# Attention block on eight cores: the low parts of batch 0's q on GpSimd, and the order of batch 0's last steps

**Profiler page.** The page is one execution under the profiler, slowest core; times in us unless marked ns, Lnnn a source line. Parts: engine busy times, 40 slices in busy tenths (PEclk is TensorE's granted clock), DMA queues, the critical chain, the costliest instruction groups (busy, mean ns, idle before and its releaser), DMA issues.

```text
span 362.2 us, 9534 instructions; the slowest of 8 cores (358.7 to 362.2 us)
## 1 busy us (share of the span) xinstructions
PE 337.0 (93%) x3729; PEld 285.3 (79%) x3729; DVE 288.5 (80%) x662; ACT 315.6 (87%) x563; POOL 298.5 (82%) x255
## 2 busy tenths in 40 slices
PE   6653999999899999999999999999999999999995
PEld 2322898888788787888888787888788788898994
DVE  3996588888878888898888889898878887877511
ACT  2676699999999999999999999999999999979723
POOL 3365698999989998999999999999999899969701
PEclk9895899999999999999999999999999999999999
DMA  6547563858559474736748483748747350413031
GB/s 159 205 74 196 111 172 36 149 134 124 178 78 227 76 137 118 164 124 117 191 75 232 72 152 108 146 141 117 189 76 175 60 133 2 98 35 57 6 61 58
DMA packets 29134, 43.12 MB, mean 119 GB/s; under 512 B 3232, under 2 KB 21024, under 8 KB 29088
## 3 DMA queue, kind: packets, MB, share of 16 engines
q0 software_dynamic: 4320, 15.73, 27.9%
q1 hardware_dynamic: 24624, 26.68, 25.5%
q10 hardware_dynamic: 144, 0.09, 0.2%
HBM read 16.40 MB, written 26.08 MB: 117 GB/s over the span
## 4 chain that ended last, share of the span: by engine, by line
PE 75%; DMA 11%; DVE 6%; SPq 5%; issue 2%; ACT 0%; POOL 0%; DVEq 0%; POOLq 0%
PE zpsums L391 24%; PE energy L360 13%; PE zpsums L387 8%; PE zpsums L389 8%; PE zpsums L388 8%; DMA q_sta<-q_kept 7%; SPq L313 5%; DMA q_kept<-q_parts 3%; PE bank_a L454 3%; DVE energy L584 2%; PE bank_a L446 2%; PE bank_a L448 1%; PE bank_a L447 1%; PE bank_b L438 1%; PE bank_b L437 1%
## 5 line engine op out<-in xcount | busy, mean ns | idle before, releaser
L584 DVE TENSOR_SCALAR_CACHE_REDUCE energy<-energy,nbeta 128x1024 f32<-128x1024 f32 x126 | 161.6, 1283 | 27.6 <-PE energy L360 27.6
L998 POOL TENSOR_TENSOR prob_pair<-wide,prob_pair 128x1024 bf16<-128x1024 f32 x75 | 159.5, 2135 | 11.9 <-ACT prob_pair L816 9.1
L387 PE MATMUL zpsums<-ut_hi,prob_pair 128*128 128x129 f16 x595 | 108.9, 222 | 2.4 <-issue 2.3
L391 PEld LDWEIGHTS zpsums<-ut,prob 128*128 128x128 f32 x762 | 101.1, 192 | 9.9
L391 PE MATMUL zpsums<-ut,prob 128*128 128x129 f32 x762 | 109.0, 279 | 0.0
L388 PE MATMUL zpsums<-ut_lo,prob_pair 128*128 128x129 bf16 x595 | 108.9, 219 | 0.0
L389 PE MATMUL zpsums<-ut_hi,prob_pair 128*128 128x129 f16 x595 | 108.9, 220 | 0.0
L804 ACT ACTIVATE wide<-energy,nbias_up 128x1024 f32<-128x1024 f32 x75 | 83.7, 1116 | 9.5 <-DVE nbias_up L589 8.1
L360 PE MATMUL energy<-q_mov,q_sta 128*128 128x512 f16 x252 | 76.4, 387 | 12.8 <-DMA q_sta<-q_kept 9.2
L816 ACT ACTIVATE prob_pair<-wide 128x1024 f16<-128x1024 f32 x60 | 63.7, 1062 | 0.1
L387 PEld LDWEIGHTS zpsums<-ut_hi,prob_pair 128*128 128x128 f16 x595 | 57.9, 97 | 5.6 <-issue 3.8
(11 more groups left out here) (169 smaller groups left out, 516.1 us busy)
## 6 DMA issues: line engine op xcount, KB each, us to landing
x_sb<-in_x SPq DMA_DIRECT2D x15, 512.0 KB, 5.7
out_y<-x_sb SPq DMA_DIRECT2D x15, 512.0 KB, 6.5
out_y<-hid POOLq DMA_DIRECT2D x15, 512.0 KB, 5.5
out_y<-act_t POOLq DMA_DIRECT2D x15, 512.0 KB, 6.0
q_mov<-q_kept SPq DMA_DIRECT2D x60, 64.0 KB, 4.0
q_sta<-q_kept SPq DMA_DIRECT2D x60, 64.0 KB, 3.6
q_kept<-q_parts SPq DMA_DIRECT2D x15, 128.0 KB, 2.2
x_sb<-in_x SPq DMA_DIRECT2D x2, 256.0 KB, 3.9
```

What stands on the lines that cost most here:

```text
L387: pe.matmul(z, hi, ut_hi[:, b % 2, n, :], start=(n == first), stop=False)
L391: mm = pe.matmul(z, prob_f32(b, n)[:, cols], ut[:, b % 2, n, :], start=(n == first), stop=(n == last))
L584: lowest = dve.tensor_scalar(e_block(b, k)[:, :], e_block(b, k)[:, :], nbeta[:, :], None, ALU.mult, ALU.min, accum_out=nbias[:, k:k + 1])
L998: pool.tensor_tensor(prob_lo(b, n), wide[:, n, :], prob_hi(b, n), ALU.subtract).then_inc(pool_lo_done, 1)
```

**Timings so far.**

| what | value |
|---|---|
| time, median of 3 runs | 363.65 us (363.51 to 364.67) |
| profiled execution, its own time | 363.94 us |
| span of its slowest core (core 7) | 362.2 us |
| spans of the eight cores | 358.7 to 362.2 us |
| PE busy | 337.0 us (93%) |
| DVE busy | 288.5 us (80%) |
| ACT busy | 315.6 us (87%) |
| POOL busy | 298.5 us (82%) |
| DMA | 43.12 MB, mean 119 GB/s |

**Computes.**

```python
def _layernorm(x, axis=-1, eps=1e-05):
    m = jnp.mean(x, axis=axis, keepdims=True)
    v = jnp.var(x, axis=axis, keepdims=True)
    return (x - m) / jnp.sqrt(v + eps)

# x (128, 128, 1024), adj (128, 128), wq (32, 128), all f32; wv = wt = adj
h = jnp.maximum(_layernorm(x, axis=-1), 0.0)
x_q = jnp.einsum('dc,bcn->bnd', wq, h)
x_k = jnp.einsum('dc,bcn->bdn', wq, h)
energy = jnp.einsum('bnd,bdm->bnm', x_q, x_k)
attn = jax.nn.softmax(energy, axis=-1)
attn = attn / (EPS + attn.sum(axis=1, keepdims=True))
x_v = jnp.einsum('dc,bcn->bdn', wv, h) + bv[None, :, None]
x_r = jnp.einsum('bdn,bnm->bdm', x_v, attn)
t = jnp.einsum('dc,bcn->bdn', wt, h - x_r) + bt[None, :, None]
t = (t - bn_mean[None, :, None]) * jax.lax.rsqrt(bn_var + BN_EPS)[None, :, None]
t = t * gamma[None, :, None] + beta[None, :, None]
return x + h + jax.nn.relu(t)
```

**Modification.** VectorE no longer writes `q_sta` of batch 0 in place; it makes only `q_mov`, and GpSimd copies the low parts from groups 2 and 3 of `q_mov` into groups 1 and 3 of `q_sta` (`low_sta`), a column half at a time, with a semaphore of its own (`sta_done`). One mask column falls away, and `split_done` counts two fewer. The split of batch 1's q goes ahead of the row minimum of block 3. The last row minimum of batch 0 goes ahead of batch 2's statistics, and the second `invert_rowsum` of batch 0 goes ahead of batch 3's. On GpSimd the order becomes: the two copies, batch 1's normalization, two more copies, `g_lo`, the addition of batch 0's `hid` to the output, and only then batch 1's `hid_lo`; the second `scale_u` of batch 0 goes ahead of batch 1's addition.

```diff
@@ -153,8 +154,8 @@
         t_scale = sb("t_scale", [P, 1])
 
         wv_sb, wq_sb, wt_sb = first_sb[:, 0:C], first_sb[:, C:C + D], more_sb
-        mask_mov, mask_sta, var_p, gamma_p, bt_p, mean_p, beta_p, bv_p = (
-            first_sb[:, C + D + i:C + D + i + 1] for i in range(8))
+        mask_mov, var_p, gamma_p, bt_p, mean_p, beta_p, bv_p = (
+            first_sb[:, C + D + i:C + D + i + 1] for i in range(7))
 
         max_rows, max_all = bank_b[0:2, 0:P], bank_b[:, P:P + 2]
 
@@ -184,6 +185,7 @@
         row_done = sem("row_done")
         nbias_done = sem("nbias_done")
         mov_done = sem("mov_done")
+        sta_done = sem("sta_done")
         split_done = sem("split_done")
         inv_done = sem("inv_done")
         down_done = sem("down_done")
@@ -301,7 +303,7 @@
 
             def move_q(b):
                 kept = q_kept[b % 2]
-                sp.wait_ge(split_done, b + 2)
+                sp.wait_ge(split_done, b)
                 if b >= 3:
                     sp.wait_ge(q_moved, 8 * 16 * (b - 2))
                 sp.dma_start(kept.rearrange("j d a n -> (j d) a n"), q_parts[:, b % 2, :, :]).then_inc(q_stored, 16)
@@ -350,9 +352,10 @@
                 if b and k == 0:
                     pe.wait_ge(q_moved, 8 * 16 * b)
                 elif k == 0:
-                    pe.wait_ge(mov_done, 1)
+                    pe.wait_ge(mov_done, 2)
+                    pe.wait_ge(sta_done, 2)
                 elif b == 0 and k == HB:
-                    pe.wait_ge(split_done, 2)
+                    pe.wait_ge(sta_done, 4)
                 if b or k >= 3:
 
                     pe.wait_ge(prob_done, T * b + k - (1 if b else 2))
@@ -421,12 +424,12 @@
             def project_u(b, g):
 
                 if b == 0 and g == 0:
-                    pe.wait_ge(split_done, 1)
+                    pe.wait_ge(mov_done, 1)
                     pe.wait_ge(g_low_done, 1)
                 elif g:
                     pe.wait_ge(u_raw_done, 2 * b + 1)
                 elif has(b + 1):
-                    pe.wait_ge(split_done, b + 3)
+                    pe.wait_ge(split_done, b + 1)
                 else:
                     pe.wait_ge(u_raw_done, 2 * b)
                 s = b % SLOTS
@@ -462,7 +465,7 @@
                 elif b:
                     pe.wait_ge(relu_done, 2 * b)
                 else:
-                    pe.wait_ge(split_done, 3)
+                    pe.wait_ge(split_done, 1)
                 wt_hidden(b, halves(g), bank_a[:, :])
                 add_zt(b, range(g * HB, (g + 1) * HB), bank_a[:, :])
 
@@ -643,18 +646,11 @@
                 dve.wait_ge(limit_step, 3)
                 dve.reciprocal(kappa[:, :], u_pow2[:, :].bitcast(F32)).then_inc(limit_step, 1)
 
-            def split_first_q(g, mov=True, sta=True):
-
-
+            def split_first_q(g):
                 bank, half = bank_a if g else bank_b, halves(g)
-                high = q_sta[:, 0, half]
                 dve.wait_ge(qhi_done, g + 1)
-                if mov:
-                    ins = dve.scalar_tensor_tensor(q_mov[:, 0, half], high, mask_mov, bank[:, :], ALU.mult, ALU.add)
-                    if g == 1:
-                        ins.then_inc(mov_done, 1)
-                if sta:
-                    dve.scalar_tensor_tensor(high, high, mask_sta, bank[:, :], ALU.mult, ALU.add).then_inc(split_done, 1)
+                dve.scalar_tensor_tensor(q_mov[:, 0, half], q_sta[:, 0, half], mask_mov, bank[:, :], ALU.mult,
+                                         ALU.add).then_inc(mov_done, 1)
 
             def split_q(b):
                 dve.wait_ge(qhi_done, b + 2)
@@ -722,30 +718,30 @@
             split_first_q(0)
             both_stats(1)
             aggregate(1)
-            split_first_q(1, sta=False)
-            split_first_q(1, mov=False)
+            split_first_q(1)
             dve.wait_ge(setup_dve, scale_done)
             row_max(0, 0)
             row_max(0, 1)
             limit_u()
             row_max(0, 2)
+            split_q(1)
             row_max(0, 3)
-            split_q(1)
             add_c(0, 0)
             row_max(0, 4)
             invert_rowsum(0, 0)
             add_c(0, 1)
             row_max(0, 5)
             row_max(0, 6)
+            row_max(0, 7)
             both_stats(2)
             aggregate(2)
-            row_max(0, 7)
+            invert_rowsum(0, 1)
 
             for c in range(1, B):
                 if has(c + 2):
                     both_stats(c + 2)
-                invert_rowsum(c - 1, 1)
                 if has(c - 2):
+                    invert_rowsum(c - 1, 1)
                     low_ut(c - 1, 0)
                 row_max(c, 0)
                 if has(c - 2):
@@ -1029,11 +1025,22 @@
             step(pool.tensor_tensor(bias1[:, :], bias0[:, :], bn_scale[:, :], ALU.mult))
             step(pool.tensor_tensor(bias[:, :], bias1[:, :], beta_p, ALU.add))
 
+            def low_sta(g):
+                pool.wait_ge(norm_done, g + 1)
+                pool.wait_ge(mov_done, g + 1)
+                for i, (to, rest) in enumerate(((1, 2), (3, 3))):
+                    pool.tensor_copy(q_sta[to * D:(to + 1) * D, 0, halves(g)],
+                                     q_mov[rest * D:(rest + 1) * D, 0, halves(g)]).then_inc(sta_done, 1)
+                    pool.wait_ge(sta_done, 2 * g + i + 1)
+
+            pool.wait_ge(setup_pool, steps[0])
+            low_sta(0)
+            layer_norm(1)
+            low_sta(1)
             pool.wait_ge(setup_act, G_HIGH)
             pool.tensor_tensor(g_lo[:, :], g_f32[:, :], g_hi[:, :], ALU.subtract).then_inc(g_low_done, 1)
-            layer_norm(1)
+            add_hidden(0)
             low_hidden(1)
-            add_hidden(0)
             pool.wait_ge(limit_step, 4)
             pool.tensor_tensor(den_scale[:, :], neg_mu[:, :], kappa[:, :], ALU.mult).then_inc(scaled_done, 1)
             pool.tensor_tensor(c_scaled[:, :], c_row[:, :], kappa[:, :].to_broadcast([P, C]),
@@ -1046,10 +1053,12 @@
             assert steps[0] == WT_PARTS_DONE
             scale_u(0, 0)
             layer_norm(2)
+            scale_u(0, 1)
             add_hidden(1)
 
             for c in range(1, B):
-                scale_u(c - 1, 1)
+                if has(c - 2):
+                    scale_u(c - 1, 1)
                 if has(c + 1):
                     low_hidden(c + 1)
                     add_hidden(c + 1)
@@ -1083,10 +1092,9 @@
 
 
     group = np.arange(P) // D
-    masks = np.stack([np.where(group >= 2, -1.0, 0.0), np.where(group % 2 == 1, -1.0, 0.0)], axis=1)
+    mask = np.where(group >= 2, -1.0, 0.0).astype(np.float32)
     weights = {
-        "first": np.concatenate([adj, wq.T, masks.astype(np.float32), np.stack([var, gamma, bt, mean, beta, bv], axis=1)],
-                                axis=1),
+        "first": np.concatenate([adj, wq.T, np.stack([mask, var, gamma, bt, mean, beta, bv], axis=1)], axis=1),
         "more": np.ascontiguousarray(adj.T),
     }
     cores = [{"x": np.ascontiguousarray(part), **weights} for part in np.split(x, CORES)]
```

**Effect.** New time over old: 0.9924, so faster.

| | time, median | ratio to before |
|---|---|---|
| before, in the same comparison | 363.58 us | 1 |
| changed kernel | 360.75 us (360.39 to 361.43) | 0.9924 (0.991 to 0.9938) |

The change saves 2.8 us. The profiled execution took 360.57 us; its slowest core, core 3, spans 358.8 us, and the eight cores span 356.4 to 358.8 us (before 358.7 to 362.2 us). One execution of the kernel before (404 us) and one of an experiment (396 us) ran slower at a lower granted clock on four cores; the times and ratios of this document are of the others, and as the ratios were not formed as quotients of the medians, the two can differ by up to 0.1%.

The account below looks back on a forecast made before the run. The prediction took batch 1's q's trip through DRAM, with TensorE idle, as the bound. An earlier split (1.0 us) and a less disturbed store (0.8 us) summed to 1.8 us, giving 361.8 us, within 360.3 to 363.2 us.

Parts of the forecast that it names:

- The bound: Prologue: batch 1's q returning from DRAM sets the end; TensorE has nothing from 26.1 us until 32.79 us.
- The store: Store of batch 1's q, 3.92 us against a 2.2 us median: issuing batch 0's addition earlier saves 0.8 us.
- The split: VectorE's split of batch 1's q starts near 20.8 us instead of 21.81 us, saving 1.0 us.
- The loads: Loads of batch 1's q behind the store, the last 3.30 us: they keep their length.
- The clock term of zero: Clock at 0.50 from 29 us, back at 1.00 only after 38 us: the stretch only shifts, costing zero.
- The way to slower: GpSimd copies of 1.0 us each make hid_lo end 1 us later and delay the store: 364.7 us; slower had 0.07.

**Why the prediction was right in direction and range, and where its sum was off.**

The main cause of the gain is that the accumulating DMA that adds batch 0's `hid` to the output (512 KB, issued by GpSimd) no longer runs beside the store of batch 1's q (128 KB). Moving that one issue ahead of `hid_lo` in the old kernel, with nothing else, took it from 363.9 to 362.1 us (ratio 0.9949); moving it back in the changed kernel left only 0.15% of the 0.76%. The forecast said 361.8 us, 1.8 us less; the kernel took 360.75 us, 2.8 us less. It had the right path and the right mechanism; its terms were off in both directions, and that their sum came within 1.1 us is in part luck.

- **The bound was right.** The forecast held that batch 1's start, and so the end, hangs on q's way through DRAM while TensorE stands idle. TensorE's wait ahead of batch 1's energies was 6.90 us on core 0 before, and 2.45 us and 0.33 us after; the first sums behind it start 3.3 us earlier (medians 34.5 and 31.3 us), and the time fell by 2.8 us.
- **The store was right in kind and mis-sized.** The forecast counted 0.8 us for it, part of the gap between 3.92 us and the store's median of 2.2 us. From the store's issue to the first load it took 4.04 us (median of the cores) before and 1.71 us after: 2.3 us. Three things were missed. The median of fifteen stores is no floor: on core 0 before, the fifteen delays from a store's issue to the first load's ran from 1.75 to 5.00 us, and with the addition out of the way the store of batch 1 takes 1.7 us. Core 7, from which the forecast read, had the third-shortest of the eight delays (3.93 us, with up to 5.00 us elsewhere), while the time is that of the slowest core. And the forecast expected a part of the overlap to stay, with the addition issued "almost 3 us earlier"; by its own order it was issued at 16.6 us instead of 20.36 us, 3.8 us earlier, and with the median landing of 5.5 us over by about 22 us, 1 us behind the store's issue (an estimate from these numbers). On core 0 it was issued at 16.38 us instead of 19.89 us, and the whole delay went. The Trainium skill, "DMA: Bandwidth & Descriptors", section "Issuing engines are not separate DMA queues", says that DMAs started from different engines run on the same 16 DMA engines and interleave. The trace agrees with that rule: beside the addition, which on core 0 kept the DMA share at 0.93 to 1.06 in three stretches of four, the small store took 3.8 to 5.0 us, and without it 1.7 us, though SyncE issued it and GpSimd the addition.
- **The split was over-counted.** The split is VectorE's operation that makes the low part of batch 1's q, right ahead of the store. The forecast gave it 1.0 us: it let `hid_lo` end 0.4 us sooner, and the split, by passing the fourth minimum, start as soon as ScalarE's copy was done. Its start moved by 0.2 us in the median and by 0.31 us on core 0. On core 7, from which the forecast read, it moved from 21.81 to 20.66 us, but 0.62 us of that comes from the first loads of this core, behind which VectorE's first work began at 4.98 us before and at 4.36 us after. Counted from each core's first work, the split starts 0.25 us earlier in the median. What releases the split is the line from GpSimd's `hid_lo` over TensorE and ScalarE's copy, and in the changed kernel VectorE stood waiting for it for 1.64 us. With the split put back behind the minimum the kernel took 360.81 us (ratio 0.9916, against 0.9924 for the change as it was). With `q_sta` written by VectorE again it took 361.17 us against 361.08 us for the same kernel with GpSimd's copies. Neither part is worth anything measurable.
- **A term was missing.** The forecast had no term for the order at the end of batch 0. Before, on core 0, the last exponential of batch 0 was over at 30.8 us and q came only at 33.0 us. Once q comes back at 29 us, batch 1's second energy block waits for the last exponential of batch 0. With the last row minimum, the last reciprocals and the last scaling of u back in the old order, that exponential began 2.0 us later on core 0 and the kernel's ratio was 0.9941: about 0.6 us, though the intervals overlap. Some of this repays the change's own early split, which pushes batch 0's later minima back: with the split behind the fourth minimum again, the exponential began 0.7 us earlier on core 0.
- **The loads did not quite keep their length.** The forecast held that they would. From the first load's issue to batch 1's energies it took 6.8 us before and 6.4 us after (medians of the cores), but 7.5 us in the old kernel with only the addition moved, where one issue of a load took 0.74 to 2.10 us instead of 0.43 us. That lost part of what the store had gained there, and its cause is open.
- **The clock term of zero was fair.** On core 0 the granted clock is at half (1.2 of 2.4 GHz) from 29.7 to 36.6 us before and from 30.1 to 33.5 us after; ahead of the fall TensorE had had no work since 26.2 us before, and only 0.6 us of work since 26.7 us after. TensorE worked in 3.5 us of the slow stretch before (from 33.05 us) and in 3.4 us of it after.

The stretches that show it, core 0, before and then after (granted clock third from the right):

```profile
32.00:33.00 1.00, 0.00 (x0) 0.00 (x0) 0.00 (x0) 1.00 (x2) 0.23 (x1) 0.50 0.35 37
36.00:37.00 1.00, 1.00 (x9) 1.00 (x8) 0.97 (x3) 0.97 (x3) 0.00 (x0) 0.72 1.02 270
37.00:38.00 1.00, 1.00 (x12) 1.00 (x11) 0.11 (x1) 1.00 (x2) 0.00 (x0) 1.00 1.09 291
```

```profile
29.00:30.00 1.00, 0.61 (x2) 0.11 (x2) 0.97 (x2) 1.00 (x2) 0.00 (x0) 1.00 0.45 172
30.00:31.00 1.00, 0.88 (x3) 0.51 (x4) 1.00 (x4) 0.07 (x1) 0.63 (x2) 0.54 1.01 389
34.00:35.00 1.00, 1.00 (x12) 1.00 (x11) 0.38 (x3) 0.99 (x2) 1.00 (x1) 1.00 0.88 66
```

- **The way to slower did not come.** It needed GpSimd copies of 1.0 us; one took 0.60 to 0.61 us (a pair 1.28 us), so that `hid_lo` started at 17.22 us on core 0 instead of 17.68 us before.

So the forecast had 1.5 us too little for the store, 0.8 us too much for the split, and left out about 0.6 us of the end of batch 0. The terms as measured, 2.3, 0.2 and 0.6 us, give 3.1 us; they are medians of cores, while the time of 2.8 us less is that of the slowest core. What stays open is why single cores still differ by over 2 us within one execution of the changed kernel (356.4 to 358.8 us). In three of the four long cores the first loads landed late and the first sums of batch 0 started about 2 us later than elsewhere; core 1 was on time there and lost its time later. The table of weights has one column less in the changed kernel; with that column put back the kernel took 361.08 us, so the row width is not shown to cause it.

**What to carry to other kernels.**

When a small DMA is on the path that sets the end, look at what else the DMA engines do in that very stretch before shortening the compute ahead of it: here one exchange of two lines in the GpSimd queue gave 1.8 us by itself, while all other moves of the change without it gave 0.6 us. The parts do not add up to the 2.8 us of the whole: the order at the end of batch 0 could pay only once q came back early. Take the undisturbed length of a transfer from its shortest instances, not from its median, and read several cores, not one. And before counting an operation's length as saved, ask what its successor waits for once it is gone.

**What the runs showed of the hardware.**

- A store of 128 KB was followed by the load that waits for it 1.7 us after its issue when no accumulating DMA ran beside it, and 3.8 to 5.0 us after its issue beside one of 512 KB. In the fullest stretches on core 0, where that DMA kept the 16 engines at a share of 0.93 to 1.06, they moved only 66 to 205 GB/s; in a stretch of other DMAs (30 to 31 us of the changed kernel, share 1.01) they moved 389 GB/s.
- GpSimd copied 32 partitions x 512 columns of f16 in 0.60 to 0.61 us, while VectorE's multiply-add that it replaced took 0.66 us of the chain for 128 x 512.
- The landing of the same first loads differed by up to 1.7 us between cores of one execution (VectorE's first work at 4.27 to 5.95 us), and in that execution the three late cores spanned 358.5 to 358.8 us, four of the five others 356.4 to 356.7 us.
- One issue of a 64 KB load on SyncE's queue, mostly 0.43 us, took 0.74 to 2.10 us on the eight cores of the kernel with only the addition moved, and batch 1's energies started 7.5 us behind the first load there instead of 6.8 us (medians); no run shows what stalled it.
